# A Mamba block with a gated feed-forward layer on one core: both ends of the program rebuilt, and the gate's silu as one activation function

### What does this kernel compute?

```python
# x: 8 batches x 512 steps x 256 features, float32; d_inner 512, 16 states, conv of 4 taps
def attn(x, ...):
    xi, z = split(x @ in_proj_w)                       # 512 + 512 columns
    xi = silu(causal_depthwise_conv4(xi) + conv_b)
    dt, B, C = split(xi @ x_proj_w)                    # 16, 16, 16 columns
    dt = softplus(dt @ dt_proj_w + dt_proj_b)
    h[t] = exp(dt[t] * A) * h[t-1] + dt[t] * xi[t] * B[t]   # 512 channels x 16 states
    y[t] = sum_n h[t] * C[t] + D * xi[t]
    new = (y * silu(z)) @ out_proj_w
    fg = sigmoid(x @ fg_w + fg_b)
    return fg * x + (1 - fg) * new
def ffn(x, ...):                                       # hidden 768, int32 weights / 127
    return (silu(x @ wg.T) * (x @ wu.T)) @ wd.T
x = layernorm(x + attn(x)); x = layernorm(x + ffn(x))
```

### What does the change do?

At the start: B and C of the first 8 states of the first batch no longer come back through DRAM. TensorE multiplies the 32 rows by a column of the identity matrix that is repeated 128 times, which puts one row on all 128 partitions of a work bank, and ScalarE copies the bank to SBUF (16 rows). The other 8 states still come by DMA. The first batch's channel group 0 is convolved by TensorE, as in the later batches, and not by VectorE. Small weights are loaded through ScalarE's DMA queue, the wait of the first matmul is for one load in place of three, and table loads for exp and softplus are asked for earlier.

At the end: the ninth pass is replaced by functions `finish`. For the last batch the feature gate is worked out earlier; the part of the output projection that doesn't need channel group 3 (and the residual) is done at steps 60 to 63 of the eighth batch; both layernorms and the final store go in halves of two blocks of 128 rows; the feed-forward matmuls take the three work banks in turn.

In every batch: the gate was `tanh(g/2)` on ScalarE, then `(tanh + 1) * g` on VectorE, with 0.5 in Wdown. It is now `silu(g)` on ScalarE alone, and the VectorE instruction and the factor are gone.

```diff
...
+        def tanh_of(b):
+            spare = XT[:, (b + 1) % 2, :, :].rearrange("p k t -> p (k t)").rearrange("p (t d) -> p t d", d=DM)
+            return spare if b == BATCH - 1 else TanhF
+
+        def xi_copy_of(b, index):
+            return Skip[:, :] if first(b) else Ht[:, 4 + index % 2, :]
         dA = [ps(f"dA{i}") for i in range(DA_RING)]
...
-                for c in range(NS // CHUNK):
+                for c in range(EARLY // CHUNK if first(b) else 0, NS // CHUNK):
...
+                if b == BATCH:
+                    target = rows(out, b - 1, SEQ).rearrange("(t p) d -> p t d", p=P)
+                    for half in (0, 1):
+                        blocks = slice(2 * half, 2 * half + 2)
+                        sp.wait_ge(out_ready, b + half)
+                        sp.dma_start(target[:, blocks, :], X1[:, (b - 1) % 2, blocks, :]).then_inc(stored, 16)
...
+            def spread_row(i):
+                n, of_c = divmod(i, 2)
+                row = n + NS * of_c
+                bank = take(spread_bank(i), spread_copied, 0, 1, i + 1)
+                nc.tensor.matmul(bank[:, :], Id[0:2 * NS, row:row + 1].to_broadcast([2 * NS, P]), Dbl[0:2 * NS, :],
+                                 start=True, stop=True).then_inc(spread_done, 1)
...
+            def out_proj_begin(b, t):
+                if t == 0:
+                    reach(pe, gt_copied, b, NK, NK - 1)
+                    pe.wait_ge(xn_loaded, level(b, 16, 16))
+                if t % 2 == 0:
+                    take(BANK["nf"][t // 2], mixed, b, 2, t // 2 + 1)
+                rows = W[BANK["nf"][t // 2]][:, (t % 2) * DM:(t % 2 + 1) * DM]
+                nc.tensor.matmul(rows, Id[:, :], X1[:, b % 2, t, :], start=(t % 2 == 0), stop=False, skip_group_check=True)
+                for c in range(NK - 1):
+                    nc.tensor.matmul(rows, Gt[:, c, t * P:(t + 1) * P], Wout[:, c, :], start=False, stop=False,
+                                     skip_group_check=True)
+
+            def out_proj_end(b, t):
+                c = NK - 1
+                rows = W[BANK["nf"][t // 2]][:, (t % 2) * DM:(t % 2 + 1) * DM]
+                mm = nc.tensor.matmul(rows, Gt[:, c, t * P:(t + 1) * P], Wout[:, c, :], start=False, stop=(t % 2 == 1),
+                                      skip_group_check=True)
+                if t % 2:
+                    mm.then_inc(nf_done, 1)
+
             def x1_transpose(b, c):
...
+            def finish(b):
+                g_transpose(b, NK - 1)
+                reach(pe, gt_copied, b, NK, NK)
+                for t in range(TB):
+                    out_proj_end(b, t)
+                for half in (0, 1):
+                    bank = take(BANK["x1t"][half], x1t_copied, b, 2, half + 1)
+                    reach(pe, x1_ready, b, 1, 1 + half)
+                    for c in range(KM):
+                        for t in (0, 1):
+                            mm = nc.tensor.transpose(bank[:, (2 * c + t) * P:(2 * c + t + 1) * P],
+                                                     X1[:, b % 2, 2 * half + t, c * P:(c + 1) * P], Id[:, :])
+                    mm.then_inc(x1t_done, 1)
+                for c in range(NC):
+                    hidden(b, c, ffn_bank(b, "gate", c), Wgate, gate_done, silu_g)
+                    hidden(b, c, ffn_bank(b, "up", c), Wup, up_done, hid_ready)
+                for t in range(TB):
+                    down(b, t)
...
+                    if b == BATCH - 1:
+                        for t in steps(PE_AT, "last", s):
+                            out_proj_begin(b, t)
...
+            for j in CONV_PE:
+                conv(b, j)
...
             dt_arg(b, 0)
+            spread_row(0)
             dt_arg(b, 1)
-            pe.wait_ge(w_post, 16 * LOADS["w_post"])
+            spread_row(1)
+            for i in range(2, 2 * EARLY):
+                spread_row(i)
...
-            def first_conv(j):
-                act.wait_ge(xi_done, j + 1)
-                nc.scalar.activation(U[:, 0, j, :], xi_bank(0, j)[:, :], ACT.Identity, bias=ConvB[:, j:j + 1],
-                                     scale=ConvW[:, j, TAPS - 1:TAPS]).then_inc(conv_begun, 1)
-
-            def first_silu(j):
-                act.wait_ge(tap_done, (j + 1) * (TAPS - 1))
-                nc.scalar.activation(U[:, 0, j, :], U[:, 0, j, :], ACT.Silu).then_inc(u_ready, 1)
+            def spread_copy(n):
+                for i, dst in ((2 * n, Bc), (2 * n + 1, Cc)):
+                    act.wait_ge(spread_done, i + 1)
+                    nc.scalar.activation(dst[:, n, :], W[spread_bank(i)][:, :], ACT.Copy).then_inc(spread_copied, 1)
...
-            def gate_tanh(b, c):
+            def gate_silu(b, c):
                 reach(act, gate_done, b, NC, ONE + c + 1)
                 reach(act, down_done, b, 2, ONE)
-                nc.scalar.activation(Ht[:, c, :], W[BANK["gate"][c]][:, :], ACT.Tanh, scale=0.5).then_inc(tanh_g, 1)
+                nc.scalar.activation(Ht[:, c, :], W[ffn_bank(b, "gate", c)][:, :], ACT.Silu).then_inc(silu_g, 1)
+
+            def finish(b):
+                gt_copy(b, NK - 1)
+                for half in (0, 1):
+                    normalize(b, shift1, Rs1, Shift1, x1_ready, half)
+                for half in (0, 1):
+                    reach(act, x1t_done, b, 2, half + 1)
+                    nc.scalar.activation(X1t[:, :, 2 * half * P:2 * (half + 1) * P],
+                                         W[BANK["x1t"][half]][:, :].rearrange("p (c t) -> p c t", c=KM),
+                                         ACT.Copy).then_inc(x1t_copied, 1)
+                for c in range(NC):
+                    gate_silu(b, c)
+                for half in (0, 1):
+                    normalize(b, shift2, Rs2, Shift2, out_ready, half)
...
+                    if first(b) and s + LEAD < EARLY:
+                        spread_copy(s + LEAD)
...
-            for dst, src in ((Dcol[:, :], d_skip), (Id[:, :], ident)):
+            for dst, src in ((ConvW[:, :, :], conv_w.rearrange("(k p) o t -> p k (o t)", p=P)), (Id[:, :], ident),
+                             (ConvB[:, :], conv_b), (NegA[:, :, :], a_log.rearrange("(k p) n -> p k n", p=P)),
+                             (Dcol[:, :], d_skip)):
                 act.dma_start(dst, src).then_inc(w_const, 16)
+            act.wait_ge(w_const, 16 * LOADS["w_const"])
+            nc.scalar.activation(NegA[:, :, :], NegA[:, :, :], ACT.Exp).then_inc(a_exp, 1)
             act.wait_ge(up_done, ONE)
             nc.scalar.activation(Shift1[:, :], Eps[:, 0, :], ACT.Silu)
-            act.wait_ge(w_in, 16 * LOADS["w_in"])
             b = 0
             for j in range(NK):
-                first_conv(j)
+                if j in CONV_PE:
+                    xi_copy(b, j)
+                else:
+                    conv_begin(b, j)
             for j in range(NK):
-                first_silu(j)
-            act.wait_ge(w_scan, 16 * LOADS["w_scan"])
-            nc.scalar.activation(NegA[:, :, :], NegA[:, :, :], ACT.Exp).then_inc(a_exp, 1)
+                conv_silu(b, j)
+            skip(b, 0)
+            nc.scalar.activation(Shift1[:, :], Eps[:, 0, :], ACT.Softplus)
             dbl_copy(b)
             softplus(b, 0)
             softplus(b, 1)
+            for n in range(LEAD):
+                spread_copy(n)
             act.wait_ge(a_ready, 1)
             batches(iteration)
...
+                if k == 0 and first(b) and n < EARLY:
+                    pool.wait_ge(spread_copied, 2 * n + 1)
...
-            def gate_silu(b, c):
-                reach(dve, tanh_g, b, NC, c + 1)
-                nc.vector.scalar_tensor_tensor(Ht[:, c, :], Ht[:, c, :], 1.0, W[BANK["gate"][c]][:, :],
-                                               ALU.add, ALU.mult).then_inc(silu_g, 1)
-
             def gate_up(b, c):
                 reach(dve, up_done, b, NC, ONE + c + 1)
                 dve.wait_ge(silu_g, level(b, NC, c + 1))
-                nc.vector.tensor_tensor(Ht[:, c, :], W[BANK["up"][c]][:, :], Ht[:, c, :], ALU.mult).then_inc(hid_ready, 1)
+                nc.vector.tensor_tensor(Ht[:, c, :], W[ffn_bank(b, "up", c)][:, :], Ht[:, c, :], ALU.mult).then_inc(hid_ready, 1)
...
+            def finish(b):
+                rows = (slice(0, 2), slice(2, 4))
+                last_product(b)
+                gated(b, NK - 1)
+                for half in (0, 1):
+                    mix_term(b, half)
+                    mix(b, half)
+                    reach(dve, stats1, b, TB, 2 * half + 2)
+                    aggregate(Stats1, Mv1, mv1, half)
+                    variance(b, mv1, Mv1, 4 * EPS, Rs1, var1, half, rows[half])
+                for half in (0, 1):
+                    row_shift(b, Mv1, Rs1, rs1, Shift1, shift1, half, rows[half])
+                for c in range(NC):
+                    gate_up(b, c)
+                for half in (0, 1):
+                    residual(b, half)
+                    reach(dve, stats2, b, TB, 2 * half + 2)
+                    aggregate(Stats2, Mv2, mv2, half)
```

(72 more changed lines are left out.)

89 lines of the change are left out of this document (53 added, 36 removed).

### Where does the old version spend its time?

One profiled execution on the slowest core, in us unless ns is written; L12 is line 12 of the kernel. 1 busy time (PEld: TensorE's weight loads), 2 busy tenths in 40 slices (PEclk: granted clock), 3 DMA queues, 4 the chain that ended last, 5 costly groups with the idle time before them and its releaser, 6 DMA issues.

```text
span 1076.8 us, 13513 instructions
## 1 busy us (share of the span) xinstructions
PE 909.0 (84%) x4424; PEld 641.4 (60%) x4424; DVE 990.1 (92%) x1271; ACT 641.0 (60%) x948; POOL 955.1 (89%) x780
## 2 busy tenths in 40 slices
PE   5667779799879988799879989799879997798876
PEld 2335556547656576557656576557656586657734
DVE  4899989999999999999999999999999999999522
ACT  4556556846767665856767565956667664654221
POOL 0899999999999999999999999999999999999200
PEclk9766779899989999899999999899998998799889
DMA  6700171004600153003600153003600062000000
GB/s 211 327 1 1 42 259 54 1 1 159 215 1 1 42 216 117 1 1 140 223 12 1 42 194 138 1 1 132 242 0 1 33 244 79 1 1 1 20 0 20
DMA packets 25557, 85.53 MB, mean 79 GB/s; under 512 B 4088, under 2 KB 13950, under 8 KB 17295
## 3 DMA queue, kind: packets, MB, share of 16 engines
q1 hardware_dynamic: 25198, 84.60, 21.3%
q10 hardware_dynamic: 288, 0.07, 0.0%
HBM read 79.94 MB, written 4.72 MB: 79 GB/s over the span
## 4 chain that ended last, share of the span: by engine, by line
POOL 69%; issue 14%; DVE 8%; PE 6%; DMA 1%; ACT 1%; POOLq 0%; SPq 0%; DVEq 0%; ACTq 0%
POOL DBu L731 45%; POOL Prod L739 20%; POOL DtU L717 3%; DVE Prod L795 2%; PE Y L442 2%; DVE dA L795 2%; DVE Prod L804 1%; DVE U L783 1%; POOL Rs L722 1%; PE workC L482 1%; PE workC L462 1%; DVE Ht L857 1%; PE workA L411 0%; DVE FgS L930 0%; PE workB L492 0%
## 5 line engine op out<-in xcount | busy, mean ns | idle before, releaser
L731 POOL TENSOR_TENSOR DBu<-DtU,Bc 128x512 f32<-128x512 f32 x512 | 642.1, 1282 | 3.1 <-DMA Bc<-bc_rows 3.1
L609 ACT ACTIVATE dA<-Dt,NegA 128x512 f32<-128x512 f32 x512 | 337.3, 683 | 220.9 <-DVE Prod L804 217.4
L795 DVE TENSOR_TENSOR_SCAN dA<-dA,DBu 128x512 f32<-128x512 f32 x296 | 358.8, 1218 | 13.1 <-POOL DBu L731 12.6
L442 PE MATMUL Y<-Id,Prod 128*128 128x128 f32 x2048 | 295.0, 294 | 55.2 <-DVE Prod L804 32.7
L442 PEld LDWEIGHTS Y<-Id,Prod 128*128 128x128 f32 x2048 | 254.5, 152 | 125.8 <-DVE Prod L804 48.4
L739 POOL TENSOR_TENSOR Prod<-Prod,Cc 128x512 f32<-128x512 f32 x216 | 278.3, 1288 | 15.1 <-DVE Prod L795 15.0
L795 DVE TENSOR_TENSOR_SCAN Prod<-dA,DBu 128x512 f32<-128x512 f32 x216 | 260.9, 1212 | 3.8 <-ACT dA L609 2.8
L804 DVE TENSOR_TENSOR Prod<-dA,Cc 128x512 f32<-128x512 f32 x296 | 197.8, 669 | 0.0
L482 PE MATMUL workA<-Gt,Wgate 128*128 128x512 f32 x160 | 78.6, 615 | 0.8 <-ACT Gt L648 0.8
L722 POOL TENSOR_TENSOR Rs<-Rs,MinusHalf 128x4 f32<-128x4 f32 x16 | 16.1, 1007 | 69.8 <-DVE Rs L839 69.0
L482 PE MATMUL workB<-Gt,Wup 128*128 128x512 f32 x160 | 76.7, 603 | 0.0
(11 more groups left out here) (106 smaller groups left out, 1177.0 us busy)
## 6 DMA issues: line engine op xcount, KB each, us to landing
Bc<-bc_rows SPq DMA_DIRECT2D x32, 1024.0 KB, 6.8
Cc<-bc_rows SPq DMA_DIRECT2D x32, 1024.0 KB, 6.0
XT<-in_xT SPq DMA_DIRECT2D x8, 512.0 KB, 3.6
X<-in_x SPq DMA_DIRECT2D x8, 512.0 KB, 4.0
out_dram<-X SPq DMA_DIRECT2D x8, 512.0 KB, 9.4
Win<-in_in_w SPq DMA_DIRECT2D x2, 512.0 KB, 5.1
Ht<-in_gate_wT SPq DMA_DIRECT2D x1, 768.0 KB, 7.7
Ht<-in_up_wT SPq DMA_DIRECT2D x1, 768.0 KB, 9.2
```

What stands on the lines that cost most here:

```text
L442: mm = nc.tensor.matmul(Y[:, t * P:(t + 1) * P], Prod[:, slot, t * P:(t + 1) * P], Id[:, :], start=False, stop=(n == NS - 1), is_transpose ...
L609: nc.scalar.activation(dA[unit % DA_RING][:, :], Dt[:, k, :], ACT.Exp, scale=NegA[:, k, n:n + 1]).then_inc(dA_ready, 1)
L731: nc.gpsimd.tensor_tensor(DBu[:, unit % DBU_RING, :], DtU[:, k % 2, :], Bc[:, n, :], ALU.mult).then_inc(dBu_ready, 1)
L795: nc.vector.tensor_tensor_scan(h, bank, DBu[:, unit % DBU_RING, :], 0.0, ALU.mult, ALU.add).then_inc(h_ready, 1)
```

### What were the times without the change?

| what | value |
|---|---|
| time, median of 3 runs (lowest to highest) | 1077.5 us (1076.39 to 1078.87) |
| the profiled execution: its time, its span | 1078.59 us, 1076.8 us |
| VectorE busy | 990.1 us (92%) |
| GpSimd busy | 955.1 us (89%) |
| TensorE matmul busy | 909.0 us (84%) |
| ScalarE busy | 641.0 us (60%) |
| ScalarE activation table loads | 90, of 1283 ns each |
| the chain that ended last: GpSimd, VectorE, TensorE | 69%, 8%, 6% of the span |
| VectorE (L857), the gate's multiply | 48 in the kernel, six per batch |

### What was expected?

The prediction took VectorE and GpSimd together to bound the kernel between the ends, and single chains to bound the ends. Its sum was 1077.5 - 5.5 (start) - 10.5 (end) + 2 (middle) = 1063.5 us, range 1049 to 1079.

### Faster or slower?

Slower: a run takes 1.4% more time than it did.

The changed kernel takes 1091.15 us (median of 4 runs, 1090.66 to 1097.89) against 1077.4 us before: ratio 1.0137 over the runs, 95% interval 1.0106 to 1.0169 (the two medians alone give 1.0128). It is 13.7 us slower. The profiled execution took 1091.09 us, with a span of 1089.3 us.

The account below looks back on a forecast made before the run.

Parts of the forecast that it names:

- 5.5 us of gain: Start: first DBu (a unit's input term on GpSimd) at about 24 us, not 30.18; ScalarE's copies slow first units a little.
- 2 us were forecast for all batches: Middle: scan waits against the saved gate multiply, about even per batch, 2 us lost over seven batches.
- 10.5 were forecast: End: gain 10.5 us, from the shorter output projection chain and from halves at the last layernorm and store.
- The step that failed: Start: B spread by TensorE helps bring the first DBu to about 24 us; 16 ScalarE copies slow first units a little.
- an earlier first matmul: Start: the late first matmul lies ahead of the first DBu; part of the 5.5 us start gain, not sized alone.
- one channel group less for VectorE: Start, convolution: less VectorE work helps bring the first DBu to about 24 us; not sized alone.
- waits of 3.5 to 5 us a batch: Middle: silu's table loads make ScalarE the limit, its lead is used up, and scans wait 3.5 to 5 us a batch.
- 4 us saved by the multiply: Middle: each gate saves a 0.66 us multiply on VectorE, 4 us a batch.
- a forecast of 9 us: End, output projection to first gate matmul: three quarters of the projection leave the chain, halves overlap normalizing, 9 us less.
- a forecast of 1.5 us: End: halves at the last layernorm and the store give 1.5 us; feed-forward matmuls stay as long.
- The forecast's strongest slower way: Middle: table loads stop scans 7 us a batch, 3 us net; seven batches lose 21 us, giving 1082 us.

### Why was the prediction wrong?

The forecast was 14 us faster; the kernel is 13.7 us slower. By the traces, the start cost 12.7 us where 5.5 us of gain were forecast. The six middle batches lost 5.1 us where 2 us were forecast for all batches. The last batch lost 3.7 us where nothing was forecast, and the tail gained 9.0 us where 10.5 were forecast.

**Main cause, the start.** The step that failed is that spreading B and C by TensorE would get B to GpSimd early and then cost only ScalarE's 16 copies. The forecast priced no matmul. A row spread in fp32 took 1.71 us at the granted clock of 0.50, and a unit needs two rows, 3.4 us, where a unit took 1.9 us on average in the middle batches before (122.1 us for 64) and 2.8 us in the first ten. All 16 rows stand one behind the other in TensorE's program from 25 to 53 us. The first ten units took 36.8 us in place of 28.4. The first DBu was 2.2 us earlier, but the first scan came 3.7 us later (35.3 in place of 31.6 us), because ScalarE made four copies, three of them waiting for their matmuls, and then a table load, before the first decay. With the spreading alone taken out, the second batch started at 157.6 in place of 168.1 us and the kernel took 1085.7 us; with the matmuls in bfloat16 and all copies left where they were, it started at 157.2 us and the kernel took 1082.7 us. With the silu also undone, the spreading's price was 10.1 us (1083.9 against 1073.8 us).

**The convolution and the loads.** The forecast counted on an earlier first matmul and on one channel group less for VectorE. The first matmul started at 7.34 us against 7.21 before: it no longer waited for the small loads, but for the large load of the weights, which landed as late. The convolution's matmuls ended at 19.5 us, all four silus stood behind them, and x_proj, which had run along with them, ran after them: the copy of its result started at 24.04 in place of 23.16 us. With spreading and silu both undone, the second batch still started 1.0 us later than before. These differences are no larger than what one execution differs from the next: in the six profiled kernels with the new start that copy stood at 23.7 to 25.2 us. None of them had it earlier than the kernel before, so the forecast gain isn't there; how large the loss is stays open.

**The gate.** That silu isn't in the table that exp and tanh share was right, and so were ScalarE's 15 us more per batch (33.2 us busy in place of 18.2 in the stretch of the six gates) and that scans would wait. The size was off. The forecast set waits of 3.5 to 5 us a batch against 4 us saved by the multiply that VectorE no longer does, and lost 2 us in all; the silu costs 7.3 us in the full change and 11.9 us with the spreading out. Both terms were too large, the credit by far more. With tanh alone in silu's place (no table loads, no multiply; the gate's product is left out) the kernel took 1070.8 us. So the loads cost 14.9 us against 1085.7 us with silu, about 2 us a batch, and the removed multiplies are worth 3.0 us against 1073.8 us with tanh and multiply, where the forecast had 28 us in seven batches. The stretch of the gates fell from 34.1 to 32.0 us, but later in the same batch VectorE was held back to GpSimd's pace: one small layernorm instruction took 2.4 to 3.4 us in place of 0.3 to 0.7 and ended each time with GpSimd's product (units 56 to 64 took 18.8 to 19.7 us in place of 16.7 to 17.0). The profile before had shown that GpSimd was busy for 33.7 of 33.7 us.

**The end.** Forecast 10.5 us, measured 9.0 us from the last scan to the end. The path from the output projection to the first gate matmul is 9.9 us shorter (10.7 against 20.6 us), for a forecast of 9 us, and from there to the end 3.2 us shorter (40.4 against 43.6 us), for a forecast of 1.5 us. What the forecast left out is the price ahead of it: the last gating multiply starts 7.8 us after the last scan in place of 3.9 us, behind the early projection's matmuls, and the feature gate moved forward stops the scans for 3 us in the last batch. That the tail came out near the forecast is thus in part luck. With spreading and silu undone, the last batch took 3.4 us more and the tail 7.6 us less.

So what is left of the change without spreading and silu pays, by 3.6 us (ratio 0.9963), of which 2.0 us of the trace lie in middle batches where no cause is shown; the two others together cost 17.3 us. The forecast's strongest slower way, the table loads alone with 1082 us, had a true cost but not the main one: with the tanh gate put back the kernel still took 1083.9 us.

What stays open: the two costs together are 4.6 us less than the sum of the two, each measured without the other. In the traces the difference is spread over the first batch (1.9 us), the middle (0.5), the last batch (1.7) and the tail (1.0), and part of it may be what one execution differs from the next. Middle batches with silu take 37.0 and 35.3 us for the same units by turns; whether that depends on how far ScalarE is ahead when it enters the stretch was not tried.

### What carries over to other kernels?

Price every instruction that a change adds on the engine that gets it, at the clock that the profile shows for that stretch, and ask what else stands behind it in that engine's program: here a wait of 3.1 us for the way through DRAM was cheaper than 26 us of matmuls that the other engines had to wait for one by one. A function that needs another activation table costs two loads each time it is put between exps, so an exact form within the same table (tanh and a multiply) can be cheaper though it takes one instruction more: here 1073.8 against 1085.7 us. And taking work from one of two engines that are both full can give little: 32.1 us of multiplies taken from VectorE, with GpSimd as full as before, gave 3.0 us.

### What did the hardware show that was not expected?

- From 36 to 58 us TensorE was busy for 21.22 of 22 us, mostly with fp32 matmuls of 32 rows, and the granted clock stayed at 0.50. With bfloat16 rows it was 0.50 as well while rows were spread (36 to 40 us, TensorE busy for 1.69 us), and 0.87 from 40 to 58 us, when the next batch's input projection and the scan's own matmuls had taken their place. In that trace the rows were quicker at the same low clock.
- Spreading a row of 512 fp32 columns took 1.71 us at that clock, in two instructions of 0.85 us; having only 32 rows to multiply made it no shorter (the gate matmuls with 128 rows at 1048.92 us took 3.34 us for four such instructions, partly at that clock). The Trainium skill's page "FP8 and Floating Point Precision", section "TensorE Precision Notes", says that true fp32 takes four passes; with one column a cycle, 4 x 512 columns at 1.2 GHz are 1.71 us, an estimate that the trace bears out.
- A silu with the two table loads around it took 3.20 us from the first load to the next decay (593.04 to 596.24 us), 2.57 us of it loads, with no more than 0.02 us between the instructions.
- The 128x4 VectorE instruction of the second layernorm took 2.4 to 3.4 us in the six middle batches of one kernel and 0.3 to 0.7 us in another, and ended each time within 0.04 us of the end of a product on GpSimd. The program lets it wait for nothing of GpSimd's. A profile counts such time as busy.
